# FFN rows turned by VectorE in 32-by-32 blocks and laid out by transfers between partitions, instead of TensorE transposes between the FFN batches

**Profiler page.** How to read it: one execution, slowest core, us unless ns; L and a number is a source line. 1 busy time by engine, 2 the same in 40 slices (tenths; PEclk the granted TensorE clock), 3 DMA queues, 4 the chain that set the end, 5 groups by cost and what they waited for, 6 DMA issues and landing times.

```text
span 364.8 us, 4309 instructions
## 1 busy us (share of the span) xinstructions
PE 356.7 (98%) x1485; PEld 196.3 (54%) x1485; DVE 201.8 (55%) x319; ACT 161.7 (44%) x252; POOL 106.3 (29%) x85
## 2 busy tenths in 40 slices
PE   8999999999999999999999999999999999999994
PEld 4544545455345555565555556555555655555553
DVE  0799797899975567356463324637233373333235
ACT  3674573735535524334366536345632233422230
POOL 0032002020000001009535554853670059930003
PEclk9999999999999999999999999999999999999998
DMA  7996743314200000000000000000000003500003
GB/s 245 429 410 213 294 139 113 119 57 124 106 2 1 0 0 0 0 0 0 2 0 0 0 0 1 0 3 1 0 0 0 0 0 149 198 0 0 0 0 115
DMA packets 7788, 24.81 MB, mean 68 GB/s; under 512 B 992, under 2 KB 1248, under 8 KB 6752
## 3 DMA queue, kind: packets, MB, share of 16 engines
q1 hardware_dynamic: 7632, 24.40, 18.2%
q10 hardware_dynamic: 144, 0.26, 0.2%
HBM read 20.46 MB, written 4.19 MB: 68 GB/s over the span
## 4 chain that ended last, share of the span: by engine, by line
PE 88%; DVE 9%; issue 2%; POOL 0%; ACT 0%; DVEq 0%; POOLq 0%
PE bank L787 22%; PE bank L788 22%; PE bank L796 12%; PE bank L797 12%; PE bank L744 8%; PE bank L710 4%; PE bank L720 4%; DVE raw L361 2%; PE bank L725 1%; PE bank L732 1%; DVE x_all L394 1%; DVE magic L354 1%; PE bank L750 1%; DVE y L551 1%; DVE hT_lo L399 1%
## 5 line engine op out<-in xcount | busy, mean ns | idle before, releaser
L475 DVE SCALAR_TENSOR_TENSOR attn<-bank,scales,attn 128x512 f32<-128x512 f32 x48 | 36.0, 750 | 102.9 <-PE bank L788 97.3
L796 PE MATMUL bank<-down_q,f_hi 128*128 (+1 forms) x188 | 82.7, 440 | 0.3 <-DVE f_lo L480 0.3
L797 PE MATMUL bank<-down_q,f_lo 128*128 (+1 forms) x188 | 74.3, 395 | 0.0
L787 PE MATMUL bank<-hT_hi,gate_q 128*128 128x512 f16 x192 | 73.2, 381 | 0.8 <-DVE magic L544 0.8
L788 PE MATMUL bank<-hT_lo,gate_q 128*128 128x512 f16 x192 | 72.8, 379 | 0.0
L787 PE MATMUL bank<-hT_hi,up_q 128*128 128x512 f16 x192 | 72.8, 379 | 0.0
L788 PE MATMUL bank<-hT_lo,up_q 128*128 128x512 f16 x192 | 72.8, 379 | 0.0
L675 ACT ACTIVATE f_hi<-attn 128x512 fp32r<-128x512 f32 x47 | 29.7, 632 | 86.4 <-DVE attn L475 86.4
L672 ACT ACTIVATE attn<-bank,scales 128x512 f32<-128x512 f32 x48 | 32.8, 683 | 60.2 <-PE bank L788 60.2
L744 PE MATMUL bank<-attnT,xT 128*128 128x512 f32 x128 | 56.9, 594 | 0.6 <-DVE x_all L394 0.4
L480 DVE TENSOR_TENSOR f_lo<-attn,f_hi 128x512 fp32r<-128x512 f32 x47 | 37.6, 800 | 32.8 <-ACT f_hi L675 32.8
(11 more groups left out here) (70 smaller groups left out, 340.7 us busy)
## 6 DMA issues: line engine op xcount, KB each, us to landing
raw<-in_w_all SPq DMA_DIRECT2D x18, 512.0 KB, 6.0
x_all<-in_x_rows SPq DMA_DIRECT2D x4, 1024.0 KB, 11.1
xT<-in_x_cols SPq DMA_DIRECT2D x4, 1024.0 KB, 7.9
out_x<-x_all SPq DMA_DIRECT2D x12, 256.0 KB, 2.1
ctxT<-in_ctx_cols SPq DMA_DIRECT2D x7, 256.0 KB, 6.4
out_x<-y SPq DMA_DIRECT2D x4, 256.0 KB, 2.1
ctxT<-in_ctx_cols ACTq DMA_DIRECT2D x1, 256.0 KB, 3.5
wT<-in_wqk SPq DMA_DIRECT2D x2, 128.0 KB, 3.3
```

Source lines behind the costliest of these rows:

```text
L475: nc.vector.scalar_tensor_tensor(fused[:, q, :], gu_bank[q][1][:], col(scales, j * 2 + (IT + q)), silu[:, q, :], ALU.mult, ALU.mult).then_ ...
L787: mm(dst[:], lhsT, hT_hi[:, k, :], start=(k == 0), stop=False)
L796: mm(acc_bank[l][:], hi[:, l * P:(l + 1) * P], rhs, start=start, stop=False)
L797: t = mm(acc_bank[l][:], lo[:, l * P:(l + 1) * P], rhs, start=False, stop=stop)
```

**Timings so far.**

| | us |
|---|---|
| median of 3 runs | 367.9 |
| the profiled execution | 366.6 |
| its span | 364.8 |
| TensorE busy | 356.7 |
| VectorE busy | 201.8 |
| ScalarE busy | 161.7 |
| GpSimd busy | 106.3 |

**Computes.**

```python
gate = jax.nn.silu(_quantized_matmul(x, gate_w, gate_scale))
up = _quantized_matmul(x, up_w, up_scale)
fuse = gate * up
return _quantized_matmul(fuse, down_w, down_scale)
```

**Modification.** TensorE's transposes of h are gone, for all four batches. VectorE turns each row tile of norm in blocks of 32 by 32 (turn_rows, L424 of the changed kernel) into the second half of ctxT, and 16 transfers on SP's queue (place_rows, L204) put the blocks into the right partitions, over norm itself. Each moves 32 partitions times four pieces of 512 bytes. ScalarE and VectorE make hT_hi and hT_lo from there (L644 and L430), by access patterns that put the rows in order. hT_hi and hT_lo are double, so that this can be done while the batch before still computes: statistics at steps 1 to 3, layernorm at 4 and 5, turn_rows at 6, hT_hi at 9, hT_lo at 9 and 10. For batch 0 the statistics are taken in batch 1 of the attention, and layernorm and turn_rows in batch 2.

At a batch boundary TensorE goes straight from step to step: the last down of a batch stands after the next batch's first gate_up. scale_output stands between fuse_up and split_fused of step 0. The flaw matmul stands ahead of the second gate_up, and its copy ahead of the fourth tile of scale_output. y is attnT. GpSimd's work is ordered anew: add_residual(0) after its first memset, the tests in two groups, the factors of the batches 2 and 3 after the residuals.

```diff
 
         norm = ctxT[:, 0:LT, :]
+
+        turned = ctxT[:, LT:2 * LT, :].rearrange("p a (j t c) -> p (a j) t c", t=LT, c=32)
+
+        hT_all = ctxT[:, 0:LT, :].rearrange("p k (i n) -> p k i n", n=P)
...
-        hT_hi = sb("hT_hi", [P, KT, L], F16)
-        hT_lo = sb("hT_lo", [P, KT, L], F16)
+        hT_hi = sb("hT_hi", [P, 2 * KT, L], F16)
+        hT_lo = sb("hT_lo", [P, 2 * KT, L], F16)
 
         silu = attn[:, 0:2, :]
...
         last_lo = sb("last_lo", [P, L], F32R)
-        y = sb("y", [P, LT, H], F32)
+
...
 
+        def by_rows(buf, k):
+
+            return buf[:, k, :].rearrange("p (t i c) -> p i t c", t=LT, i=4)
+
+        def as_landed(k):
+            return hT_all[:, k, :, :].rearrange("p i (t c) -> p i t c", t=LT)
+
...
                 sp.dma_start(ctxT[:, b * CT + k, :], ctx_cols[b, :, k, :]).then_inc(ctx_landed[b][k], 16)
+
+            def place_rows(b):
+
+                sp.wait_ge(rows_turned, b * LT + LT)
+                columns = turned.rearrange("p (k g) t c -> p k g (t c)", g=4)
+                for i in range(4):
+                    for g in range(4):
+                        sp.dma_start(hT_all[32 * g:32 * (g + 1), :, i, :], columns[32 * i:32 * (i + 1), :, g, :]
+                                     ).then_inc(hT_landed[b], 16)
 
...
             load_xT(3)
-            for t in range(11, 3 * NJ):
+            for t in range(11, 14):
                 load_weights(t)
+            place_rows(0)
+            for t in range(14, 3 * NJ):
+                load_weights(t)
+            for b in range(1, NB):
+                place_rows(b)
 
...
             ln_factors(3, 0)
-            ln_factors(0, 1)
             ln_factors(1, 1)
-            add_residual(0)
             pool.wait_ge(weights_done, 3 * NJ)
             nc.gpsimd.memset(flaw, 0.0).then_inc(flaw_clear, 1)
-            for t in range(5):
-                test_weights(t)
+            add_residual(0)
             ln_factors(2, 1)
-            for t in range(5, 12):
+            for t in range(12):
                 test_weights(t)
             add_residual(1)
-            for t in range(12, 16):
-                test_weights(t)
             ln_factors(3, 1)
-            for t in range(16, 3 * NJ):
+            for t in range(12, 3 * NJ):
                 test_weights(t)
             mark_flaws()
...
 
-            def copy_hT_lo(b, k, src):
+            def turn_rows(b):
+
+                for l in range(LT):
+                    dve.wait_ge(norm_done, b * LT + l + 1)
+                    nc.vector.transpose(turned[:, :, l, :], norm[:, l, :].rearrange("p (j c) -> p j c", c=32)
+                                        ).then_inc(rows_turned, 1)
+
+            def copy_hT_lo(b, k):
+                at = (b % 2) * KT + k
                 dve.wait_ge(hT_hi_done, b * KT + (k + 1))
-                nc.vector.tensor_tensor(hT_lo[:, k, :], src[:], hT_hi[:, k, :], ALU.subtract
+                nc.vector.tensor_tensor(by_rows(hT_lo, at), as_landed(k), by_rows(hT_hi, at), ALU.subtract
                                         ).then_inc(hT_lo_done, 1)
 
             dve.wait_ge(consts_landed, 16)
...
                 x_statistics(b + 1)
-                if b == NB - 2:
+                if b == 1:
                     for l in range(LT):
                         h_parts(0, l)
                     h_statistics(0)
+                if b == NB - 2:
+                    turn_rows(0)
                 else:
...
+                    if b == last - 1 and l == LT - 1:
+                        dve.wait_ge(flaw_filled, 1)
+                        nc.vector.tensor_copy(flaw_all, gu_bank[1][1][:]).then_inc(flaw_copied, 1)
...
             for b in range(NB):
-
-                at = [6, 2, 2, None][b]
                 for n in range(IT):
+                    fuse_up(b, n // 2, n % 2)
+                    if b and n == 0:
+                        scale_output(b - 1)
                     if b == last and n == IT - 1:
-                        fuse(b, n, last_hi, last_lo)
+                        split_fused(b, n // 2, n % 2, last_hi, last_lo)
                     else:
-                        fuse(b, n)
+                        split_fused(b, n // 2, n % 2)
                     if b == 0:
-                        weights_beside(n)
-                    if n == at:
-                        h_parts(b + 1, 0)
-                        h_parts(b + 1, 1)
-                    elif at is not None and n == at + 1:
-                        h_parts(b + 1, 2)
-                        h_parts(b + 1, 3)
-                        h_statistics(b + 1)
-                if b < last:
-                    for k in range(KT):
-                        copy_hT_lo(b + 1, k, gu_bank[k // 2][k % 2])
-                    scale_output(b)
-                if b == last - 1:
-                    dve.wait_ge(flaw_filled, 1)
-                    nc.vector.tensor_copy(flaw_all, gu_bank[1][1][:]).then_inc(flaw_copied, 1)
+                        if n in subtract_beside:
+                            subtract_magic(subtract_beside[n])
+                        if n in magic_beside:
+                            magic_numbers(magic_beside[n])
+                        if n in add_beside:
+                            add_magic(add_beside[n])
+                    if b < last:
+
+                        if n in (1, 2):
+                            h_parts(b + 1, 2 * (n - 1))
+                            h_parts(b + 1, 2 * (n - 1) + 1)
+                        if n == 3:
+                            h_statistics(b + 1)
+                        if n == 6:
+                            turn_rows(b + 1)
+                        if n in (9, 10):
+                            copy_hT_lo(b + 1, 2 * (n - 9))
+                            copy_hT_lo(b + 1, 2 * (n - 9) + 1)
...
                     if b:
-                        act.wait_ge(normT_filled, b * KT)
+                        act.wait_ge(hT_lo_done, b * KT)
                 s = b + NB
...
-            def copy_hT_hi(b, k, src):
-                act.wait_ge(normT_filled, b * KT + (k + 1))
-                nc.scalar.activation(hT_hi[:, k, :], src[:], ACT.Copy).then_inc(hT_hi_done, 1)
+            def copy_hT_hi(b, k):
+                if k == 0:
+                    act.wait_ge(hT_landed[b], 16 * 16)
+                nc.scalar.activation(by_rows(hT_hi, (b % 2) * KT + k), as_landed(k), ACT.Copy).then_inc(hT_hi_done, 1)
...
+                if b == NB - 2:
+                    for l in range(LT):
+                        layernorm(0, l)
...
-            for l in range(LT):
-                layernorm(0, l)
             shift_weights(11)
             shift_weights(12)
             for k in range(KT):
-                copy_hT_hi(0, k, t_bank[k])
+                copy_hT_hi(0, k)
...
-                norm_at = [8, 5, 5, None][b]
+                norm_at = [4, 4, 4, None][b]
                 centre_at = [2, 3, 3, 2][b]
                 for n in range(IT):
                     gate_silu(b, n, last_hi if b == NB - 1 and n == IT - 1 else None)
-                    if b == 0 and n in (0, 2, 3, 5):
-                        shift_weights({0: 14, 2: 15, 3: 16, 5: 17}[n])
+                    if b == 0 and n in (0, 1, 3, 6):
+                        shift_weights({0: 14, 1: 15, 3: 16, 6: 17}[n])
...
+                    if b < NB - 1 and n == 9:
+                        for k in range(KT):
+                            copy_hT_hi(b + 1, k)
                     if b in (1, 2) and (b - 1) * IT + n < 3 * NJ:
                         square_weights((b - 1) * IT + n)
-                if b < NB - 1:
-                    for k in range(KT):
-                        copy_hT_hi(b + 1, k, gu_bank[k // 2][k % 2])
...
-
-            def transpose_rows(k, dst):
-                for l in range(LT):
-                    t = nc.tensor.transpose(dst[:, l * P:(l + 1) * P], norm[:, l, k * P:(k + 1) * P], ident[:])
-                t.then_inc(normT_filled, 1)
 
...
-                if b == NB - 1:
-                    pe.wait_ge(norm_done, LT)
-                    for k in range(KT):
-                        transpose_rows(k, t_bank[k])
...
             pe.wait_ge(scales_done, 1)
 
-            def gate_up(b, j, q, free):
-
-                first = free is None and q == 0
+            def gate_up(b, j, q, free, mark=False):
                 if free is not None:
                     pe.wait_ge(fused_done, free)
+                if mark:
+
+                    pe.wait_ge(flaws_done, 1)
+                    mm(gu_bank[q][1][:], ones[:], flaw_row[:], start=True, stop=True).then_inc(flaw_filled, 1)
                 for w, dst, filled in ((gate_q, gu_bank[q][0], gate_filled), (up_q, gu_bank[q][1], up_filled)):
+                    if mark and w is up_q:
+                        pe.wait_ge(flaw_copied, 1)
                     for k in range(KT):
-                        if first and w is gate_q:
+                        if isinstance(j, int) and j == q == 0 and w is gate_q:
```

(38 more changed lines are left out.)

35 lines of the change are left out of this document (8 added, 27 removed).

**Effect.** The edit saved 1.8% of the run time.

| | before, us | after, us |
|---|---|---|
| timed runs, median (lowest to highest) | 367.88 (367.75 to 367.90) | 360.77 (360.46 to 361.67) |
| the profiled execution | 366.6 | 361.01 |
| its span | 364.8 | 359.2 |
| TensorE busy | 356.7 | 350.7 |
| VectorE busy | 201.8 | 214.4 |

The ratio of the timed runs is 0.9822, 95% interval 0.9808 to 0.9836: faster by 7.1 us, where 6.5 was forecast (361.4 us).

What follows compares the result with a forecast made beforehand. TensorE's queue was taken to bound the FFN, VectorE the stretch before it. -5.1 - 0.95 - 0.46 = -6.5 us on the profiled 366.6 gave 360.1; with the median's 1.3 us added, 361.4 us, range 359.8 to 365.4.

Steps and rivals of the forecast that it cites:

- Boundaries, 5.1 us: TensorE at three batch boundaries: 48 transposes leave its queue, 3 x 1.70 = 5.1 us gained.
- Flaw wait, 0.95 us: TensorE, last batch: the gate half now covers VectorE's copy of the flaws; 0.95 of 1.17 us gained.
- VectorE's stretch, -0.46 us: VectorE before the FFN: four block transposes (2.6 us) replace statistics (3.06 us) hidden in attention; net -0.46 us.
- The transfers, 9.5 us: SP's queue: a batch's 16 DMAs of 64 KB, paced by issue, take 9.5 us and fit in slack.
- the 15.1 us that had been allowed: Longest a batch's transfers may take without costing TensorE: 12.8 us until ScalarE's copies plus 2.3 us of slack.
- landed some 10 us after the fourth turn: Sign of a right forecast: a batch's 16 transfers landed some 10 us after VectorE's fourth block transpose.
- ScalarE waiting for a DMA at hT_hi: Sign of a wrong forecast: ScalarE held by the transfers at its hT_hi copies.
- the rival: Late transfers at ScalarE's wait behind step 9: 18.6 us a batch, +15.2, 376.6 us; chance 0.10.
- The estimate from it, 17.3 us: A batch's 16 transfers one behind the other, 15.2 us, 17.3 with a landing; the sum 10 us worse, 371.
- VectorE blocked by GpSimd at the boundary: Rival: GpSimd work delays VectorE's split at batch boundaries; a whole test costs 1.3 us each, 365.3 us; chance 0.10.
- The clock: Rival: clock falls in TensorE's 1.7 us pause before the FFN, +0 to +6.9 us, 365 at the middle; chance 0.04.
- first down matmul near 103.8: Sign of a right forecast: TensorE's first FFN down matmul starts near 103.8 us, against 104.22 before.

Runs made afterwards that it cites:

- the long operation: Changed kernel plus one GpSimd multiplication of 1024 columns at each boundary, between the first and second residual: 361.36 us, +0.95 by the ratios.
- the shorter tests: Changed kernel with GpSimd's weight tests multiplying 64 columns instead of 1024: 360.21 us, -0.40 against the changed kernel.

**Why the prediction came out as it did.**

**Boundaries, 5.1 us.** Right in place and cause: 1.75 us each from gate to gate (65.78 to 64.03), and 5.25 when useless transposes are put back. The forecast took 1.70.

**Flaw wait, 0.95 us.** It went. Put back into the new order it is 1.2 us. With the boundaries it makes up the 6.31 us of the FFN: 5.25 + 0.95 = 6.2.

**VectorE's stretch, -0.46 us.** -0.67 came out. The block transposes take 0.60 us each from start to start (78.07 to 80.48 for four, by the next row's start), not 0.65; the statistics of h hid in batch 1 of the attention as forecast: the row add at 65.02 of the earlier trace rows starts at 66.40 now, 1.38 us later like all the rest. The turn done twice shows that this stretch passes its length on.

**The transfers, 9.5 us.** This is the step that failed: "I take the issue as the pace, with a little between two: 16 x 0.46 + 2.1 = 9.5 us". The mechanism, the issue, was right; its size was 0.65 us and the batch's transfers took 11.8 to 12.6. The 0.46 came from the issue of big loads, the nearest rows but of another kind of transfer. It cost nothing because they stayed under the 15.1 us that had been allowed (13.9 for batch 0). The mark "landed some 10 us after the fourth turn" and the sign "ScalarE waiting for a DMA at hT_hi" for a wrong forecast both came up against it, with the time right: ScalarE's waits fell into slack. With the copies a step earlier the slack came out at 2.9 us in the batch with a square behind the copies, where 2.3 had been allowed, and at 3.8 in the others; most of the 0.6 is that the four copies take 2.19 us and not four times 0.65. In that same batch the turn came some two us late, which the sum did not have, and ScalarE's wait of 1.76 us left 1.1 of the 2.9: that the late transfers cost nothing there was in part luck. That edit also shows what late transfers cost: 5.75 us in the batch whose wait outgrew the slack, 1.7 of it the clock's, which the rival had not priced. The Trainium skill, DMA: Bandwidth & Descriptors, section Bandwidth, has 0.95 us for 64 KB (on transfers issued by GpSimd) and calls smaller ones descriptor-dominated. The estimate from it, 17.3 us, did not come; here 64 KB and 32 KB, in 128 pieces or 64, all went at 0.65 us.

**VectorE blocked by GpSimd at the boundary.** The split ended 7.5 us after the first gate matmul in the forecast, 1.3 before it is needed. In the trace an undisturbed split would have ended at 167.73, 1.13 us ahead of the down matmul at 168.86; it lasted until 168.53, beside GpSimd's residuals (four from 165.47 to 170.90). So the margin was real, and the residuals used all but 0.33 us of it. The rival was nearer than its chance of 0.10 says, and the long operation showed it: 0.9 us lost. The Trainium skill, SBUF — State Buffer, section SBUF: two separate sides, says that the two engines exclude each other for a whole instruction; the splits of 2.47 and 2.70 us beside tests, 0.69 without, agree. The prediction looked for it only at the boundary; in mid batch it delays the turn by two us and uses slack of the transfers.

**The clock.** "A pause of 1.7 us is shorter than that, so I expect no fall" holds for eight of the nine profiles with that pause, and the argument is refuted by the ninth, where the clock fell to 0.50 behind the same 1.86 us at a price of 1.70 - 0.32 = 1.4 us. Of the changed kernel's four timed runs in the result, the longest (361.67 us) has a mean granted clock of 0.992, the others 0.998 to 1.000; a fall in it is likely, but no row shows where. So the chance of 0.04 looks low. The end of the program was no evidence for what comes after a pause. Why one execution and not another, the runs don't tell.

**The median.** The 1.3 us between the profiled execution and the median were carried over without a reason. The likely reason is the start: the profile of before began its energies at 9.78 us, near the earliest of fourteen. Where the unprofiled runs began them, no row shows. The mark "first down matmul near 103.8" failed by that; less the 1.38 us it is 103.55.

**What to carry to other kernels.**

Price an added transfer by the issue of a transfer of its own kind; without such a row, take a wide range and see that slack covers the far end. An instruction costs its time where its engine is the bound and nothing where that engine waits, so look for the wait before taking instructions out, and then shorten the list of the engine that is waited for. When two profiles are compared, set both to an event ahead of the first change: here a start that varies by 1.4 us would have hidden a fifth of the gain.

**What had not been expected of the hardware.**

- A transfer within SBUF of 32 partitions has a price at issue that depended on neither bytes nor pieces here: 16 took 10.40, 10.38 and 10.32 us with 64 KB, half the bytes, half the pieces.
- The clock fell from 1.00 to 0.50 behind a pause of TensorE of 1.86 us in one profile and not in eight others, nor behind the pauses of 1.97 and 2.17 us of the turn done twice; behind one of 3.94 us it fell. The pause's length alone does not decide.
- VectorE's 128x512 f32 block transpose takes 0.60 us from start to start, a free split of 512 columns 0.61 (196.32 to 196.93 with the shorter tests).
- A GpSimd multiplication of 1024 columns took 1.89 us where both operands are one tile, and 2.4 us in the tests, where they are two. Whether that is the reason, no run shows.
